# One ring order for scores, maxima and projections, kept logits turned for the columns, and a unit's last values and output copy moved

**Profiler page.** How to read it: one execution, slowest core, us unless ns; L and a number is a source line. 1 busy time by engine, 2 the same in 40 slices (tenths; PEclk the granted TensorE clock), 3 DMA queues, 4 the chain that set the end, 5 groups by cost and what they waited for, 6 DMA issues and landing times. The chain is left out here.

```text
span 2527.9 us, 43977 instructions
## 1 busy us (share of the span) xinstructions
PE 2403.5 (95%) x16846; PEld 1161.7 (46%) x16846; DVE 1807.7 (72%) x3005; ACT 1696.1 (67%) x3061; POOL 324.6 (13%) x513
## 2 busy tenths in 40 slices
PE   5999999999999999999999999999999999999986
PEld 2333333333333333333333344555666656666565
DVE  5899999999999999999999713344444444454465
ACT  1788888888888888888888834555555555555543
POOL 0100100101101101001000000211112121212121
PEclk6999999999999999999999999999999999999997
DMA  6222211311202222212111100000000000000000
GB/s 173 68 77 49 92 40 33 107 23 46 96 23 51 90 49 68 63 34 90 40 25 24 31 29 27 13 13 13 13 13 22 13 22 13 22 1 9 1 9 25
DMA packets 56976, 104.33 MB, mean 41 GB/s; under 512 B 8592, under 2 KB 33328, under 8 KB 54576
## 3 DMA queue, kind: packets, MB, share of 16 engines
q1 hardware_dynamic: 56768, 101.52, 14.0%
HBM read 56.90 MB, written 43.55 MB: 40 GB/s over the span
## 5 line engine op out<-in xcount | busy, mean ns | idle before, releaser
L415 ACT ACTIVATE prob<-pair 128x512 f32<-128x512 f32 x2048 | 1111.9, 594 | 226.1 <-PE pair L487 200.4
L487 PE MATMUL pair<-q_stack,k_stack 34*128 34x512 f32 x2048 | 780.2, 453 | 0.2
L477 PE MATMUL pair<-k_stack,q_stack 34*128 34x512 f32 x2048 | 742.8, 453 | 20.4 <-DMA q_stack<-z_scr 12.7
L500 PE MATMUL pair<-prob,v_pad 128*32 128x256 f32 x8192 | 655.0, 391 | 43.0 <-DVE oT L345 42.4
L325 DVE TENSOR_REDUCE blk_max<-pair 128x2 f32<-128x1024 f32 x512 | 626.6, 1224 | 56.5 <-PE pair L477 53.8
L328 DVE TENSOR_REDUCE blk_max<-pair 128x16 f32<-128x1024 f32 x512 | 626.0, 1223 | 39.3 <-PE pair L477 37.4
L487 PEld LDWEIGHTS pair<-q_stack,k_stack 34*128 34x128 f32 x2048 | 320.0, 185 | 430.9 <-ACT prob L415 322.8
L500 PEld LDWEIGHTS pair<-prob,v_pad 128*32 128x32 f32 x8192 | 161.3, 108 | 395.1 <-ACT prob L415 228.6
L477 PEld LDWEIGHTS pair<-k_stack,q_stack 34*128 34x128 f32 x2048 | 296.9, 187 | 34.7 <-issue 12.9
L1395 ACT ACTIVATE hid<-pair,w_g 128x512 f32<-128x512 f32 x128 | 87.3, 687 | 233.5 <-PE pair L1570 233.1
L1570 PE MATMUL pair<-hid,w_h 128*128 128x512 f32 x512 | 230.2, 593 | 0.7 <-ACT hid L1395 0.7
(11 more groups left out here) (188 smaller groups left out, 2320.0 us busy)
## 6 DMA issues: line engine op xcount, KB each, us to landing
q_stack<-q_scr SPq DMA_DIRECT2D x64, 256.0 KB
k_stack<-k_scr SPq DMA_DIRECT2D x64, 256.0 KB
q_scr<-X SPq DMA_DIRECT2D x7, 2048.0 KB, 6.9
k_scr<-X SPq DMA_DIRECT2D x14, 1024.0 KB, 10.7
X<-in_xT SPq DMA_DIRECT2D x8, 512.0 KB, 4.4
q_stack<-maxT SPq DMA_DIRECT2D x256, 4.0 KB
o_scr<-oT SPq DMA_DIRECT2D x256, 16.0 KB
inv<-r_scr SPq DMA_DIRECT2D x16, 256.0 KB, 3.3
```

What stands on the lines that cost most here:

```text
L415: act.activation(prob[:, tile % 2, h, :], ring[bank_of(("s", tile * G + h))][:, :], ACT.Exp, scale=SCALE0).then_inc(exp_done, 1)
L477: mm = pe.matmul(max_ps[half][:, e * CH:(e + 1) * CH], q_st[g][rows, pair, q0:q0 + P], k_st[g][rows, pair, half * CH:(half + 1) * CH], sta ...
L487: pe.matmul(ring[bank_of(turn)][:, :], k_st[g][rows, h // 2, tile * P:(tile + 1) * P], q_st[g][rows, h // 2, part * CH:(part + 1) * CH], s ...
L500: mm = pe.matmul(acc[32 * h:32 * h + 32, cols], v_pad[g % 2][:, tile, h, :], prob[:, tile % 2, h, cols], start=(tile == 0 and half == 0), ...
```

**Timings so far.**

- median of 3 runs: 2528.85 us (2527.61 to 2536.45)
- the profiled execution: 2529.64 us, span 2527.9 us
- granted TensorE clock: 0.981 of full, mean
- PE (TensorE matmul) busy: 2403.5 us, 95% of the span
- DVE (VectorE): 1807.7 us, 72%
- ACT (ScalarE): 1696.1 us, 67%
- POOL (GpSimd): 324.6 us, 13%
- attention's value matmuls, L500: 655.0 us
- exponentials of the attention, L415: 1111.9 us
- maxima, L325 and L328: 626.6 and 626.0 us

**Reference program.**

```python
# 16 heads of 8; keys in blocks of 64; the denominator counts each block as the scan leaves it
x = layernorm(x + attention16(x) @ out_w.T + out_b)
h = silu((x @ w1.T) * w1_s) * ((x @ w2.T) * w2_s)              # 128 -> 512
h = gelu((h @ h1.T) * h1_s);  h = gelu((h @ h2.T) * h2_s)      # 512 -> 512
x = layernorm(x + (h @ w3.T) * w3_s)
x = layernorm(x + softmax(causal(x @ qk @ x.T / sqrt(128))) @ x @ ov)
# soft mixture of 16 experts with 16 slots each
xn = layernorm(x) * gamma + beta
logits = unit(xn) @ unit(mu)                                   # (tokens 1024, slots 256)
dispatch = softmax(logits, over tokens);  combine = softmax(logits, over slots)
slot_out = gelu(dispatch.T @ xn @ w1 + b1) @ w2 + b2           # of each expert
x = layernorm(x + combine @ slot_out)
```

**Change tried.**

- The table of turns is replaced by the list of all fills of the ring in program order; a fill's bank is its place in the list modulo three, and it waits for the fill three places before it. No turn is kept for a projection that isn't made.
- In the first tile of a unit both halves of the last values of the unit before are issued in the first half step, none in the second; VectorE copies the accumulator in front of the unit's second maximum tile, not behind it.
- VectorE copies the row logits out of PSUM into `logits`, and the column logits are made by transposing these instead of by a second matmul on xuT; ScalarE's copy into xuT waits for the last row logits instead of the last column logits.
- In steps with i == 5 the causal values are issued earlier; in the last batches `output`, `norm_tokens` and `output_stats` move.

```diff
@@ -93,19 +93,34 @@
         psum = [half_of(pairs, i) for i in range(4, 8)]
         ring, acc = psum[0:3], psum[3]
 
-        TURNS = []
-        for tile in range(NT):
-            TURNS += [("s", tile * G + h) for h in range(G)]
-            TURNS += {1: [("p", 0)], 3: [("p", 1)], 4: [("n", 0)], 6: [("p", 2)]}.get(tile, [])
-        assert len(TURNS) % len(ring) == 0
         PIECE_TILES = (1, 3, 6)
 
         def piece_of(b, u, i):
             v = u + 1 if b == 0 and u < 2 else (None if b == 0 and u == 2 else u)
             return {1: (0, 1, 2), 2: (None, 3, None), 5: (4, 5, None)}.get(v, (None,) * 3)[i]
 
-        def bank_of(turn):
-            return TURNS.index(turn) % len(ring)
+        def ring_order():
+
+
+            yield ("n", 0)
+            for b in range(B):
+                for u in range(UNITS):
+                    unit = b * UNITS + u
+                    for tile in range(NT):
+                        for h in range(G):
+                            yield ("s", unit, tile * G + h)
+                        if tile == 4 and unit + 1 < B * UNITS:
+                            yield ("n", unit + 1)
+                        if tile in PIECE_TILES and b + 1 < B:
+                            j = piece_of(b, u, PIECE_TILES.index(tile))
+                            if j is not None:
+                                yield ("p", b + 1, j)
+
+        FILLS = list(ring_order())
+        PLACE = {fill: i for i, fill in enumerate(FILLS)}
+
+        def bank_of(fill):
+            return ring[PLACE[fill] % len(ring)]
 
         x_loaded, w_loaded = sem("x_loaded"), sem("w_loaded")
@@ -365,7 +380,7 @@
                             max_tile(unit + ahead, u + ahead, s)
                             if s == TILES - 1:
                                 row_maxima(unit + ahead, u + ahead)
-                        if i == 1 and not (first and u == 0):
+                        if i == 0 and not (first and u == 0):
                             copy_acc(unit - 1)
                         if u == 2 and i == 4 and not first:
                             den.invert(dve, b - 1)
@@ -396,7 +411,7 @@
 
                 act.wait_ge(max_turned, unit + 1)
                 wait(act, diff_kept[u % 2], (unit - u % 2) * 8)
-                act.activation(maxT[u % 2][:, :], ring[bank_of(("n", 0))][0:TOPS + G * QT, 0:P], ACT.Copy).then_inc(max_copied, 1)
+                act.activation(maxT[u % 2][:, :], bank_of(("n", unit))[0:TOPS + G * QT, 0:P], ACT.Copy).then_inc(max_copied, 1)
 
             for j in range(4):
                 copy_piece(0, j, max_ps[j // 2][:, j % 2 * CH:(j % 2 + 1) * CH])
@@ -412,7 +427,7 @@
                         wait(act, pv_done, tiles - 1)
                         for h in range(G):
                             act.wait_ge(scored, b * (UNITS * NT * G) + ((u * NT + tile) * G + h + 1))
-                            act.activation(prob[:, tile % 2, h, :], ring[bank_of(("s", tile * G + h))][:, :], ACT.Exp,
+                            act.activation(prob[:, tile % 2, h, :], bank_of(("s", unit, tile * G + h))[:, :], ACT.Exp,
                                            scale=SCALE0).then_inc(exp_done, 1)
                         if tile == 4 and not (last and u == UNITS - 1):
                             copy_max(unit + 1, u + 1)
@@ -421,34 +436,25 @@
                         if tile in PIECE_TILES and not last:
                             i = PIECE_TILES.index(tile)
                             if piece_of(b, u, i) is not None:
-                                copy_piece(b + 1, piece_of(b, u, i), ring[bank_of(("p", i))][:, :])
+                                copy_piece(b + 1, piece_of(b, u, i), bank_of(("p", b + 1, piece_of(b, u, i)))[:, :])
 
             each_batch(act, batch)
             mlp.copy_x1T(act, 0)
 
         @block.tensor
         def _(pe):
-            def wait_bank(turn, b, u, last):
-
-                unit = b * UNITS + u
-                k, back = TURNS.index(turn), 0
-                while True:
-                    k -= len(ring)
-                    if k < 0:
-                        k, back = k + len(TURNS), back + 1
-                    kind, n = TURNS[k]
-                    v = (u - back) % UNITS
-                    if kind == "n" and last and u - back == UNITS - 1:
-                        continue
-                    if kind == "p" and (b - (u < back) < 0 or piece_of(b - (u < back), v, n) is None or (last and u >= back)):
-                        continue
-                    break
+            def wait_bank(fill):
+
+                at = PLACE[fill] - len(ring)
+                if at < 0:
+                    return
+                kind, n, *rest = FILLS[at]
                 if kind == "s":
-                    wait(pe, exp_done, (unit - back) * (NT * G) + (n + 1))
+                    pe.wait_ge(exp_done, n * (NT * G) + rest[0] + 1)
                 elif kind == "n":
-                    wait(pe, max_copied, unit - back + 2)
+                    pe.wait_ge(max_copied, n + 1)
                 else:
-                    pe.wait_ge(piece_copied, (b + (1 if u >= back else 0)) * PIECES + (piece_of(b - (u < back), v, n) + 1))
+                    pe.wait_ge(piece_copied, n * PIECES + rest[0] + 1)
 
             def project(n, j, dst):
 
@@ -478,13 +484,13 @@
                                    k_st[g][rows, pair, half * CH:(half + 1) * CH], start=True, stop=True)
                 mm.then_inc(max_scored, 1)
 
-            def score_tile(b, u, tile, h, last):
+            def score_tile(b, u, tile, h):
 
                 g, part = u // 2, u % 2
-                turn = ("s", tile * G + h)
+                fill = ("s", b * UNITS + u, tile * G + h)
                 rows = head_rows(h)
-                wait_bank(turn, b, u, last)
-                pe.matmul(ring[bank_of(turn)][:, :], k_st[g][rows, h // 2, tile * P:(tile + 1) * P],
+                wait_bank(fill)
+                pe.matmul(bank_of(fill)[:, :], k_st[g][rows, h // 2, tile * P:(tile + 1) * P],
                           q_st[g][rows, h // 2, part * CH:(part + 1) * CH], start=True, stop=True).then_inc(scored, 1)
 
             def values(b, unit, u, tile, half):
@@ -504,7 +510,8 @@
 
             def turn_max(unit):
                 pe.wait_ge(max_split, unit * 2 + 2)
-                pe.transpose(ring[bank_of(("n", 0))][0:TOPS + G * QT, 0:P], max_parts[:, :], ident[:, :]).then_inc(max_turned, 1)
+                wait_bank(("n", unit))
+                pe.transpose(bank_of(("n", unit))[0:TOPS + G * QT, 0:P], max_parts[:, :], ident[:, :]).then_inc(max_turned, 1)
 
             pe.wait_ge(w_loaded, 3 * 16)
             for j in range(4):
@@ -539,18 +546,22 @@
                                 values(b, unit - 1, u - 1, NT - 1, half)
 
                         for half in range(2):
-                            score_tile(b, u, tile, 2 * half, last)
+                            score_tile(b, u, tile, 2 * half)
                             ahead_max(half)
-                            score_tile(b, u, tile, 2 * half + 1, last)
-                            values_before(half)
+                            score_tile(b, u, tile, 2 * half + 1)
+                            if tile > 0:
+                                values_before(half)
+                            elif half == 0:
+                                values_before(0)
+                                values_before(1)
                         if tile == 4 and not (last and u == UNITS - 1):
-                            wait_bank(("n", 0), b, u, last)
                             turn_max(unit + 1)
                         if tile in PIECE_TILES and not last:
                             i = PIECE_TILES.index(tile)
                             if piece_of(b, u, i) is not None:
-                                wait_bank(("p", i), b, u, last)
-                                project(b + 1, piece_of(b, u, i), ring[bank_of(("p", i))][:, :])
+                                fill = ("p", b + 1, piece_of(b, u, i))
+                                wait_bank(fill)
+                                project(b + 1, piece_of(b, u, i), bank_of(fill)[:, :])
                         if last and u == UNITS - 1 and tile == 1:
                             pe.wait_ge(loads[0][2], len(loads) * 16)
@@ -936,6 +947,7 @@
         sumsq, guarded, inv_norm = (sb(n, [P, NT]) for n in ("sumsq", "guarded", "inv_norm"))
 
         weights = sb("comb_disp", [P, NT, SL])
+        logits = [spare(3).rearrange("p (t s) -> p t s", s=SL), sb("logits", [P, QT, SL])]
         row_top, row_neg = sb("row_top_e", [P, NT]), sb("row_neg_e", [P, NT])
         row_sum, row_inv = [sb(f"row_sum{i}", [P, NT]) for i in range(2)], [sb(f"row_inv{i}", [P, NT]) for i in range(2)]
@@ -1217,6 +1230,15 @@
                 dve.tensor_scalar(row_neg[:, 2 * q:2 * q + 2], row_top[:, 2 * q:2 * q + 2], -1.0, None,
                                   ALU.mult).then_inc(row_negged, 1)
 
+            def keep_logits(f, q):
+
```

(27 more changed lines are left out.)

**Outcome.** Run time went down by 2.8%.

The kernel after takes 2458.86 us (median of 4 runs, 2457.57 to 2460.44), against 2528.31 us before (4 runs, 2527.61 to 2536.45): 69 us or 2.8% less, ratio 0.9718 with a 95% interval of 0.9698 to 0.9739. The span of the profiled execution is 2458.7 us, at a granted TensorE clock of 0.982 of full (before 0.981).

What follows compares the result with a forecast made beforehand. TensorE was taken to set the pace in the attention part and to be nearly always busy in the second. The terms summed as 2529 - 30 - 25 - 8 = 2466 us; the forecast said 2468 us, range 2447 to 2496.

Steps and rivals of the forecast that it cites:

- The ring without gaps: Attention part: 150 unused turns delay the score behind by 0.2 us each; filling the ring without gaps gives -30 us.
- The start of a unit: Attention part: hiding the accumulator's copy recovers 0.75 us less 0.35 for a later third score; net 0.4 in 63 units, -25 us.
- The way to a slower kernel: VectorE can't absorb the copy, ScalarE starves: 1.2 us more in 63 units, second-part copies' 20 us exposed; about 2594 us; slower: 0.03.
- The kept logits: Second part: sixteen transposes replace matmuls, 1.8 instead of 3.5 us a batch, -13 us at most; VectorE's extra copies leave -8 us.
- The moved statements: Second part: the moved statements at the end were counted as nothing.

**Why the prediction was right.**

The forecast was 2468 us, with 2447 to 2496 as the range; the time is 2458.86 us. The main cause of the gain is in the attention part, where the traces show 57.5 us of the 69. It has two separate pieces that the runs took apart: score blocks no longer wait behind unused places in their ring of buffers, and the first value matmuls of a unit (four heads and 512 queries) no longer wait for the copy of the accumulator. In both the mechanism was the forecast's.

- **The ring without gaps, forecast -30 us: right.** The scores pass through a ring of three PSUM banks. In it 150 turns were kept for projections that aren't made, and the score behind each needed a bank from two fills back. With the new ring order alone the kernel took 2497.88 us against 2529.16 us, 31 us less. The steps behind such turns fell from 1.43 to 1.23 us, while the wait for the copy stayed at 0.68 us.
- **The start of a unit, forecast -25 us: right, and for the reason given.** With the old unit's last values and the copy moved, and nothing else, the kernel took 2501.31 us, 28 us less. The forecast had the 0.75 us lost at each unit's start fall to 0.35, since both halves of the values now stand ahead of the third score and ScalarE starves. The trace has 0.31 us left, with ScalarE idle for 0.53 us ahead of the third score's exponential. The two halves hold that score up a little less than forecast, 1.00 us instead of 1.15. That what is left comes from this score was read from the trace and the program, and not isolated by a run.
- **Both moves are needed, which the forecast took as one.** With the values put back and the copy left ahead of VectorE's second reduction the kernel took 2490.31 us, 31 us more than the kernel after: the copy then delays the second reduction, and TensorE waits for the banks of the maxima. With the copy put back and the values left it took 3148.49 us: the wait grew to 0.97 us in a unit, and the granted clock fell to 0.50 for long stretches. The forecast had no such case; why the clock fell is open.
- **The way to a slower kernel didn't come.** By it VectorE would fail to absorb the copy and each unit would lose a whole step, 1.2 us. The trace shows 0.31 us: at the unit's start VectorE's operations begin 1.14 us apart and less, and TensorE's matmuls into the banks of the maxima have 21.1 us of idle time ahead of them in the whole kernel, where the kernel before had 20.4.
- **The kept logits, forecast -8 us: too much.** Alone they brought 4 us (2525.20 against 2529.16 us, by the interval 2 to 8), and by the traces the second part got 2.9 us shorter. Sixteen transposes take 1.8 us in the rows where the matmuls took 3.5, but a batch got only 1.0 us shorter; 0.4 us went into a longer wait for the gate's activation (1.9 against 1.5 us a batch), and the last batch got 1.2 us longer, with two of the new copies in its chain.
- **The moved statements: missed.** The forecast counted those at the end as nothing and had no term for the earlier causal values. Without these the kernel took 2465.42 us, 6.6 us more: they take away half of TensorE's wait between two pairs of gate matmuls, 15.8 us over the second part without them and 8.1 us with them. The moves at the end are worth 1.5 us: with them, but without the earlier causal values, the kernel needs 231.5 us behind the last landmark, against 233.1 us with the kept logits alone.

The parts alone add up: 31 + 28 + 4 + 6.6 = 70 us, the measured 69. In the attention part the forecast was 2.5 us short of the traces' 57.5. In the second part it said 8 us where they show 11.7, and there it came close by luck: by the traces the logits brought less than half of their term, and the moves that it left out made up for it. Of the 9 us between 2468 and 2458.86, these two are 6 us; 2 us come from saying 2468 where the sum was 2466.

**What to carry to other kernels.**

A fixed table of buffer turns, with places for work that is only sometimes there, makes the ring shallower at each unused place. Count these places, and look in the trace for a step that is late exactly behind one. At a unit's start, moving the copy out of the accumulator and moving the matmuls that finish it only helped together: with the copy moved alone, the wait changed its name and kept its length. Where TensorE waits for an activation between two fills, independent matmuls put there took away half of the wait; a list of "small moves" deserves the same reading of its waits as the large ones.

**What the runs showed of the hardware.**

With the copy behind the second reduction the values waited 0.88 us longer in a unit of some 21 us, and the kernel took 690 us more, of which that length accounts for 55 by estimate. The rest goes with the granted clock, which was 0.60 on average from 100 to 2000 us, in the attention part. The kernel before had 0.68 us of idle time in each unit and kept the granted clock at 1.00 in its stretches from 800 to 900 and from 1000 to 1100 us; the kernel with 0.95 us went down to 0.50 at 859 us in the shown stretch. That the length of the wait makes this difference was not isolated.

VectorE's reductions over 128x1024 are recorded with 1.22 us each, but start 1.13 us apart when their input is there (803.46, 804.59 and 805.72 us in the kernel after): the recorded length is 0.1 us more than the time from one to the next.
